# Sending each token to its one expert through slots in DRAM, instead of multiplying it by all eight

## What was changed

Tokens go only to their own expert. Turns 0, 1, 3 and 4 compute the gate of four batches each; the rank of a token at its expert gives its slot. Turns 1 to 6 write the tokens to their slots in a DRAM buffer (64 indirect DMAs of 128 rows, issued by GpSimd). Turns 7 and 8 read the slots back in 16 pieces of 512, multiply each by the matrix of its one expert, add the bias and write the products to a second DRAM buffer. Turns 9 to 15 fetch the products in token order (8 indirect DMAs a turn), mix them with y1 and do the second norm of two batches each; the last two batches follow after the turns. The squared attention's output of batches 0 to 13 waits in a third DRAM buffer. The cosine part of the rotation goes from GpSimd to VectorE. In the first phase the expert matrices are made between the steps, their weights are loaded later on another queue, and the slots are filled with zeros. The loops are written out.

```diff
+    for name, shape in (("disp", (E * CAP, D)), ("ye", (E * CAP, D)), ("park", (LB, NS, D))):
+        t[name] = nc.dram_tensor(name + "_scratch", shape, F32, kind="Internal").ap()
...
     @block.sync
...
         for o in range(2, 6):
             soft.load(Batch(0, o))
+        prep.experts_load()
+        prep.clear_disp()
+        for o in range(6, NB):
+            soft.load(Batch(0, o))
+            soft.store(Batch(0, o - 6))
...
+    GATED = {0: 0, 1: 1, 3: 2, 4: 3}
+    SCATTERED = {1: range(0, 11), 2: range(11, 22), 3: range(22, 32), 4: range(32, 43), 5: range(43, 54), 6: range(54, 64)}
+    EXPERTS = {7: range(0, 8), 8: range(8, 16)}
+    FINALS = {9 + k: (2 * k, 2 * k + 1) for k in range(7)}
+    TAIL = (NB - 2, NB - 1)
...
-    def pe_expert(b, c, half, turn):
-        pe.wait_ge(turn.prior.sem, turn.moved)
-        to = turn.to
-        nc.tensor.matmul(to[:], y1T[b.parity][:, c * P:(c + 1) * P], mexp[:, half * 512:(half + 1) * 512], start=True, stop=True)\
-            .then_inc(passed, 1)
...
+    def pe_made(k):
+        pe.wait_ge(f["takenT"].sem, f["takenT"].by(numbered(k)))
+        to = ring.take(pe, "made", numbered(k))
+        src = takenT[k % 2][:].rearrange("p c d -> p (c d)")
+        for c in range(TT):
+            last = nc.tensor.matmul(to[:, c * D:(c + 1) * D], src[:, c * P:(c + 1) * P], mc[:, k * 512 // CAP, 0, :], start=True, stop=True)
         last.then_inc(passed, 1)
...
-    def dve_expert(b, c, half, turn):
...
+    def dve_mix(l):
+        dve.wait_ge(gathered[l % 2], 16 * TT * (l // 2 + 1))
+        dve.wait_ge(y1_loaded[l % 2], 16 * (l // 2 + 1))
...
+        for c in range(TT):
+            q = l * TT + c
+            nc.vector.scalar_tensor_tensor(out=acc[:, c, :], in0=got[l % 2][:, c, :], scalar=w[:, q:q + 1], in1=y1[l % 2][:, c, :],
+                                           op0=ALU.mult, op1=ALU.add).then_inc(f["acc"].sem, 1)
...
-    def pool_cos(b):
...
+    def dve_cos(b):
+        dve.wait_ge(s["ms"].sem, s["ms"].by(b))
+        nc.vector.tensor_tensor(t1[:], qn[:], rope[:, 0].unsqueeze(2).broadcast_to([P, TT, H2, DA]), ALU.mult).then_inc(s["t1"].sem, 1)
...
+    def pool_scatter(q):
...
+        nc.gpsimd.indirect_dma_start(out=disp, out_offset=bass.IndirectOffsetOnAxis(ap=to_slot[:, q:q + 1], axis=0),
+                                     in_=token[l % RING][:, c, :], in_offset=None, bounds_check=E * CAP - 1,
+                                     oob_is_err=False).then_inc(scattered[j % 2], 16)
+
+    def pool_gather(l, c):
...
+        nc.gpsimd.indirect_dma_start(out=got[l % 2][:, c, :], out_offset=None, in_=ye,
+                                     in_offset=bass.IndirectOffsetOnAxis(ap=from_slot[:, q:q + 1], axis=0), bounds_check=E * CAP - 1,
+                                     oob_is_err=False).then_inc(gathered[l % 2], 16)
...
+    def pool_body(b, zero):
...
+        if turn:
             pool_mask(b, 0, 0, zero)
+            if one is not None:
+                if one == 0:
+                    pool.wait_ge(f["slots"].sem, f["slots"].by(numbered(NB // GB - 1), SLOTS.index("from_slot") + 1))
+                    all_made(pool)
+                pool_gather(one, 0)
+                pool_gather(one, 1)
             pool_mask(b, 0, 1, zero)
+            if one is not None:
+                pool_gather(one, 2)
+                pool_gather(one, 3)
+            scatter(1)
         pool_mask(b, 1, 0, zero)
+        scatter(2)
         pool_mask(b, 1, 1, zero)
+        scatter(2)
+        if one is not None:
+            pool_rstd2(one)
+            pool_gather(other, 0)
+            pool_gather(other, 1)
         pool_mask(b, 2, 0, zero)
+        scatter(1)
+        if one is not None:
+            pool_gather(other, 2)
+            pool_gather(other, 3)
         if more:
             pool_xxn(n)
             pool_res(n)
             pool_newton(n)
+        if one is not None:
+            pool_gain(one)
+        scatter(1)
         pool_mask(b, 2, 1, zero)
-        if more:
-            pool_cos(n)
+        scatter(1)
         pool_mask(b, 3, 0, zero)
+        scatter(2)
+        if one is not None:
+            pool_rstd2(other)
         pool_mask(b, 3, 1, zero)
...
+        scatter(len(qs))
+        if one is not None:
+            pool_gain(other)
...
     def dve_body(b):
...
+        if one is not None:
+            dve_mix(one)
         if more:
+            dve_qkv(n, 0)
+            dve_qkv(n, 1)
...
         if more:
             dve_ms(n)
+        if ls:
+            dve_logits(ls[3])
+            dve_gate(GATED[turn])
+        if one is not None:
+            dve_out(one)
+            dve_mix(other)
         if more:
             dve_qn(n)
             dve_swap(n)
+            dve_cos(n)
```

More of the change, by code:

```diff
@@ L329, in _ @@
         soft.memory_free(pool)
[L330 to L339, removed]
+        prep.disp_cleared(pool)
+        for b in turns:
+            squared.pool_body(b, zero)
+        squared.pool_tail()
     @block.vector
     def _(dve):
-        prep.dve_zero()
         soft.zeros_in(dve)
@@ new lines, in sp_body @@
+    def sp_body(b):
+        turn = b.number
+        if turn + 2 < NB:
+            load_x(b.next(2))
+        if 0 < turn <= TAIL[0]:
+            store_park(b.prev())
+        if turn + 1 in GATED:
+            load_tokens(GATED[turn + 1])
+        if turn in EXPERTS:
+            ks = EXPERTS[turn]
+            if ks[0] == 0:
+                all_scattered()
+                load_taken(0)
+                load_taken(1)
+            for k in ks:
+                if k + 2 < NE:
+                    load_taken(k + 2)
+                store_made(k)
+        if turn in FINALS:
+            one, other = FINALS[turn]
+            if one == 0:
+                all_made(sp)
+            load_final(one)
+            load_final(other)
+            store_out(one)
+            store_out(other)
@@ L1377, in act_body @@
+    def act_body(b):
+        n, turn = b.next(), b.number
+        more = turn + 1 < NB
+        ls = range(GB * GATED[turn], GB * GATED[turn] + GB) if turn in GATED else None
+        ks = EXPERTS.get(turn)
+        if turn:
             act_square(b, 0, 0)
+            if ks:
+                act_takenT(ks[0])
             act_square(b, 0, 1)
-        act_fqT(b, 1, (T("fq1a"), T("fq1b")))
+            if ks:
+                act_takenT(ks[1])
+        if ls:
+            act_y1T(ls[0])
+        act_fqT(b, 1)
@@ new lines, in pool_gain, with scatter @@
+    def pool_gain(l):
+        pool.wait_ge(f["z"].sem, f["z"].by(numbered(l)))
+        if l:
+            pool.wait_ge(f["outs"].sem, f["outs"].by(numbered(l - 1)))
+        nc.gpsimd.tensor_tensor(zg[:], z[:], ln[:, 2, :].unsqueeze(1).broadcast_to([P, TT, D]), ALU.mult).then_inc(f["zg"].sem, 1)
+    def pool_body(b, zero):
+        n, turn = b.next(), b.number
+        more = turn + 1 < NB
+        qs = list(SCATTERED.get(turn, ()))
+        one, other = FINALS.get(turn, (None, None))
+        def scatter(count):
+            for _ in range(min(count, len(qs))):
+                pool_scatter(qs.pop(0))
+        if turn:
+            pool_mask(b, 0, 0, zero)
+            if one is not None:
+                if one == 0:
+                    pool.wait_ge(f["slots"].sem, f["slots"].by(numbered(NB // GB - 1), SLOTS.index("from_slot") + 1))
+                    all_made(pool)
+                pool_gather(one, 0)
+                pool_gather(one, 1)
@@ new lines, in dve_out, with dve_body @@
+    def dve_out(l):
+        dve.wait_ge(f["zg"].sem, f["zg"].by(numbered(l)))
+        if l in TAIL:
+            rest = zo[l % 2]
+            dve.wait_ge(s["zo"].sem, s["zo"].by(numbered(l)))
+        else:
+            rest = parked[l % 2]
+            dve.wait_ge(park_loaded[l % 2], 16 * (l // 2 + 1))
+        if l >= 2:
+            dve.wait_ge(stored[l % 2], 16 * (l // 2))
+        nc.vector.tensor_tensor(outs[l % 2][:], zg[:], rest[:], ALU.add).then_inc(f["outs"].sem, 1)
+    def dve_body(b):
+        n, p, turn = b.next(), b.prev(), b.number
+        more = turn + 1 < NB
+        ls = range(GB * GATED[turn], GB * GATED[turn] + GB) if turn in GATED else None
+        ks = EXPERTS.get(turn)
+        one, other = FINALS.get(turn, (None, None))
+        if turn:
+            dve_residual(p)
@@ L1806, in squared_attention_and_experts @@
[L1806 to L1821 removed]
+        if one is not None:
+            dve_out(other)
```

1072 lines of the change are left out of this document (511 added, 561 removed).

## The program it belongs to

```python
x = x + attn(xn) + ffn(xn)
# attn: 16 heads of 8, RMS norm and rotation of q and k, squared causal scores without softmax
# ffn:  y1 = ln(xn + mha(xn));  y2 = ln(y1 + moe(y1))
def _moe(x, wg, w1, b1, w2, b2):          # S = 8192 tokens, E = 8 experts, cap = S // E = 1024
    gates = softmax(xf @ wg);  idx = argmax(gates)
    mask1 = one_hot(idx, E)
    loc = sum((cumsum(mask1, 0) - 1) * mask1, -1)      # rank of the token at its expert
    keep = loc < cap
    slot = where(keep, idx * cap + loc, E * cap)
    disp = zeros((E * cap, D)).at[slot].set(xf, mode='drop')
    h = einsum('ecd,edf->ecf', disp, w1) + b1
    y = einsum('ecf,efd->ecd', h, w2) + b2
    return where(keep, gate_val * y[min(slot, E * cap - 1)], 0)
```

## The kernel as it stood

| what | value |
|---|---|
| time, median of 3 runs | 919.17 us (918.85 to 920.47) |
| profiled execution: its own time, its span | 917.81 us, 916.1 us |
| busy share of the span: PE, DVE, ACT, POOL | 87%, 81%, 47%, 57% |
| busy from 400 to 600 us: PE, DVE, ACT, POOL | 186.1, 173.8, 86.9, 119.4 us of 200 |
| first 24 us: PE, DVE busy; DMA share | 8.9, 5.1 us; 0.89 |
| last product on PE ends; span ends | 906.7 us; 916.1 us |

### Its profile

How to read it: one execution, slowest core, us unless ns; L and a number is a source line. 1 busy time by engine, 2 the same in 40 slices (tenths; PEclk the granted TensorE clock), 3 DMA queues, 4 the chain that set the end, 5 groups by cost and what they waited for, 6 DMA issues and landing times.

```text
span 916.1 us, 22380 instructions
## 1 busy us (share of the span) xinstructions
PE 794.8 (87%) x8130; PEld 498.4 (54%) x8130; DVE 743.8 (81%) x2009; ACT 433.7 (47%) x929; POOL 522.4 (57%) x698
## 2 busy tenths in 40 slices
PE   3777888785989898989989998989898989989895
PEld 2656656573555465545555555555555645555553
DVE  1488888886698888888888898888888888888775
ACT  3388888833344343434443434444443434343441
POOL 4146676656366564657574655556565557574642
PEclk9799999995899997999999999999997999999998
DMA  9111122102000000000101000000000000000000
GB/s 271 37 32 52 48 58 56 51 24 58 1 13 25 13 25 13 25 12 25 32 6 36 12 25 13 25 12 25 13 25 12 25 13 25 20 17 25 2 13 12
DMA packets 31580, 28.10 MB, mean 31 GB/s; under 512 B 1360, under 2 KB 25968, under 8 KB 31472
## 3 DMA queue, kind: packets, MB, share of 16 engines
q1 hardware_dynamic: 29696, 20.98, 8.5%
q10 hardware_dynamic: 1776, 5.70, 2.0%
HBM read 18.29 MB, written 8.39 MB: 29 GB/s over the span
## 4 chain that ended last, share of the span: by engine, by line
PE 57%; POOL 13%; DVE 11%; issue 10%; ACT 8%; DMA 0%; POOLq 0%; DVEq 0%; ACTq 0%
PE bank L1211 11%; PE bank L1114 10%; POOL t L1450 6%; PE bank L1088 5%; PE bank L1159 5%; PE bank L1139 4%; PE bank L1153 4%; POOL pat L1419 3%; DVE acc L1664 3%; PE bank L1126 2%; DVE ms L1548 2%; PE bank L1169 2%; PE bank L1219 2%; ACT kTm L694 2%; DVE pT L853 2%
## 5 line engine op out<-in xcount | busy, mean ns | idle before, releaser
L1419 POOL TENSOR_SCALAR_AFFINE_SELECT pat<-pat 128x512 f32<-128x512 f32 x256 | 207.1, 834 | 206.1 <-ACT pat L1333 206.0
L1333 ACT ACTIVATE pat<-bank 128x512 f32<-128x512 f32 x256 | 138.8, 593 | 176.1 <-PE bank L1114 173.6
L1664 DVE SCALAR_TENSOR_TENSOR acc<-bank,w,acc 128x128 f32<-128x128 f32 x448 | 156.8, 350 | 24.6 <-PE bank L1211 10.9
L1211 PE MATMUL bank<-mexp,y1T 128*128 128x512 f32 x256 | 158.5, 704 | 8.3 <-DVE acc L1664 8.3
L1114 PE MATMUL bank<-qm,b_kT 32*32 32x512 f32 (+3 forms) x2048 | 145.5, 447 | 13.7 <-ACT pat L1333 12.0
L1211 PEld LDWEIGHTS bank<-mexp,y1T 128*128 128x128 f32 x256 | 43.3, 206 | 73.8 <-issue 32.9
L1351 ACT ACTIVATE zT<-bank 128x128 f32<-128x128 f32 x64 | 17.7, 277 | 131.3 <-PE bank L1159 131.3
L1153 PEld LDWEIGHTS bank<-fqT,state 128*128 128x128 f32 x480 | 64.2, 199 | 28.0 <-issue 27.9
L1159 PE MATMUL bank<-pat,vm 128*32 128x128 f32 x2048 | 70.0, 278 | 0.0
L1139 PEld LDWEIGHTS bank<-qkv,fk 128*128 128x128 f32 x480 | 61.5, 200 | 7.7 <-issue 7.7
L1139 PE MATMUL bank<-qkv,fk 128*128 128x128 f32 x480 | 64.2, 283 | 0.0
(11 more groups left out here) (152 smaller groups left out, 1594.5 us busy)
## 6 DMA issues: line engine op xcount, KB each, us to landing
xs<-x_dram SPq DMA_DIRECT2D x16, 256.0 KB
y_scratch<-y SPq DMA_DIRECT2D x16, 256.0 KB
b_xs<-x_dram SPq DMA_DIRECT2D x16, 256.0 KB, 3.2
b_y<-y_scratch SPq DMA_DIRECT2D x16, 256.0 KB, 2.8
out_dram<-outs SPq DMA_DIRECT2D x16, 256.0 KB, 2.4
w1T<-w1T_dram ACTq DMA_DIRECT2D x4, 512.0 KB, 11.7
w<-w_dram ACTq DMA_DIRECT2D x4, 512.0 KB, 13.2
pack_weights<-pack_weights_dram ACTq DMA_DIRECT2D x1, 634.0 KB, 7.8
```

The source lines that it names most:

```text
L1211: nc.tensor.matmul(to[:], y1T[b.parity][:, c * P:(c + 1) * P], mexp[:, half * 512:(half + 1) * 512], start=True, stop=True)\
L1333: nc.scalar.activation(pat[c % 2][:, g * GA:(g + 1) * GA, :].rearrange("p j q -> p (j q)"), S_BANKS[k][:], ACT.Square, scale=1.0 / DA).the ...
L1419: nc.gpsimd.affine_select(out=heads, in_=heads, compare_op=ALU.is_ge, fill=zero, base=0, pattern=[[0, GA], [1, P]], channel_multiplier=-1) ...
L1664: nc.vector.scalar_tensor_tensor(out=acc[e % 2][:, c, :], in0=src[:, k * D:(k + 1) * D], scalar=w[b.parity][:, c, e:e + 1], in1=prior, op0 ...
```

## On the chip

The edit cost 7.5% of the run time.

| | before | after |
|---|---|---|
| median, four runs of each on one chip | 919.01 us (913.22 to 920.47) | 985.44 us (983.19 to 992.20) |
| ratio to the kernel before | 1 | 1.0748 [1.0678, 1.0817] |
| profiled execution: span, mean granted clock | 916.1 us, 0.931 | 983.2 us, 0.825 |

What follows compares the result with a forecast made beforehand. With dense work gone, the serial chain from projections to the turned q, about 33 us, was to hold a plain turn. Terms of -34, 0, +5, +8 and -12 us gave 919 - 33 = 886 us, range 838 to 938.

Steps and rivals of the forecast that it cites:

- With the dense work out, and gates and scatters in, turns 0 to 6 come to 37.5 us each, 34 us less in all: Turns 0 to 6: dense expert products and weighted sums removed, gates and scatters added, about 37.5 us a turn, -34 us.
- A plain turn is held by a serial chain of about 33 us: Plain second-phase turn: held from the projections through normalisation and rotation to the turned q, about 33 us.
- Gates and scatters: Turns 0 to 6: gates and scatters bring a plain turn of about 33 us to about 37.5 us.
- The first phase gains 12 us: First phase: no wait at its start for expert weights, and the first turn's gate preparation goes, -12 us.
- Turns 9 to 14 cost 43 us each, 5 us more in all: Turns 9 to 14: eight gathers, two norms and a mix between row sums and rotation, about 43 us each, +5 us.
- Two norms one after the other at the end: +8 us: End of the kernel: two norms run one after the other behind the last product, +8 us.
- an indirect DMA's price: GpSimd: 1.0 us for each of 64 scatters and 64 gathers, taken between operations of 0.30 and 1.47 us.
- the expert turns: The two expert turns: they wait for slots to land and end even.
- The other side that was named: GpSimd: indirect DMAs over 2 us delay masks and Newton steps; with DRAM hand-over waits about 945 us; slower 0.25.
- the cosine product on VectorE: Rotation: moving the 3.68 us cosine product, which stands on the chain, from GpSimd to VectorE helps shorten a plain turn.

## Looking back

### Why the prediction was wrong

The kernel after took 985.44 us, 7.5% more than before, where 886 us had been forecast. The main cause is that the work that the change adds to VectorE, GpSimd and TensorE was put at places where another engine waits for it in order, in the first phase, in the turns with a gate, in those with two norms and at the end, while the work that it removes gives back little: with six of the eight experts left out of the kernel before, and nothing added, a turn fell from 43 to 41.0 us. With the added work moved to other places and the expert weights loaded from the start on another queue, the same algorithm took 919.57 us, ratio 1.0006 [0.9976, 1.0037], and with the slot arithmetic moved too 908.57 us, ratio 0.9906 [0.9877, 0.9935].

- **"With the dense work out, and gates and scatters in, turns 0 to 6 come to 37.5 us each, 34 us less in all": measured 43.0 us each, 1.3 us less in all. This step failed, and it carried the sum.** The forecast took 9.7 us of products and 9.4 us of sums out of a turn, let the products that stay keep their price, and gave gates and scatters together 4.5 us a turn. Neither held. Cutting six of the eight experts on both engines in the kernel before gained only 38 us over all sixteen turns, with steady turns of 41.0 us; cutting them on VectorE alone gained 31.5 us. The dense products on TensorE were all but free: without three quarters of their columns the steady turn was 41.0 us, with them 40.7 us. Without them the granted clock fell (0.92 against 0.99 there; 0.75 in a plain turn of the kernel after against 0.96 before), and what stayed took longer, so that TensorE was still busy for 36.8 of 40.4 us. (A smaller slip: these seven turns took 43.2 us each before, not 42.3, so that 37.5 us would have meant 40 us less.)
- **"A plain turn is held by a serial chain of about 33 us": at best 36.1 and 36.5 us.** That is the length of turns without gate, gather or indirect DMA, with the indirect DMAs replaced by plain transfers. The indirect DMAs brought such turns to 38.2 and 40.4 us.
- **Gates and scatters were given 4.5 us a turn on top of the 33 us; the turns with a gate took 44.4 to 46.1 us, and still 43.8 to 44.9 us with no indirect DMA at all.** The change puts the gates of all 16 batches into four turns. They held TensorE for 34.1 us in turns 0 to 4, where a turn of the kernel before spent 2.2 us on its one batch; seven such turns are 15 us, so turns 0 to 6 got 19 us more of TensorE's time for gates than seven turns had before, and the forecast names no such move. With the indirect DMAs replaced by plain transfers TensorE was busy for 37.65 us in a gate turn and for 31.63 us in one without, and idle for 7.1 and 4.5 us. This is read from the traces; no run took the gates' products out. One of the waits was tried: the slot arithmetic stood at the head of the next turn, ahead of features that TensorE waits for, and moving it to the end of its own turn took the ratio from 1.0006 to 0.9906, some 9 us.
- **"The first phase gains 12 us": it lost 21.5 us, by the order of two engines' work.** TensorE made each expert product at the end of its step, and VectorE waited for it at the head of the next, 35.3 us in eight waits. With product and copy inside the step the phase was 20.5 us shorter, and with the weights loaded from the start as well it ended at 175.0 us, 12.5 us earlier than before. The size of the term was right, for an order that the change didn't have; the forecast didn't ask at which place in its step each engine would meet the product.
- **"Turns 9 to 14 cost 43 us each, 5 us more in all": the stretch from turn 9 to the last product cost 28 us more.** Turns 10 to 13 took 46.9 to 48.4 us. VectorE waited 5.4 us for gathered rows with the projections' copy behind the mix, and the norms stood ahead of the normalised q and k. With them moved behind the projections and the rotation the kernel was 29.5 us faster, some 24 us of it in these turns and behind them, and the turns took 42.2 to 44.2 us, about the forecast length.
- **"Two norms one after the other at the end: +8 us": +16.3 us.** Eight gathers at 1.3 us, all behind the last mask, held GpSimd before the first norm's power. With plain transfers in their place the stretch after the last transpose was 20.8 us shorter; issuing four of them earlier gained 2.4 us, for they then held up the last masks, and TensorE waited 2.2 and 2.7 us for those.
- **Right: an indirect DMA's price, and the expert turns.** Forecast 1.0 us of GpSimd for 128 rows, between two operations of other lengths and so partly luck; measured 1.11 us with 0.3 us of issue before it. The expert turns came out 1.8 us longer, forecast even. The other side that was named, masks and Newton steps queueing behind indirect DMAs of over 2 us, exists at 1.11 us each: with all 128 replaced by plain transfers the kernel took 931.3 us, 54 us less, and at 1.0123 [1.0059, 1.0186] still was not faster than before. Its 945 us were also mis-added: half of 128 us on top of 886 us is 950 us.
- **The clock goes with it, but raising it by filler doesn't help.** From 400 to 800 us it fell from 0.95 to 0.83 of the full 2.4 GHz, between its levels of 1.2 and 2.4 GHz; ten products took 2.34 us at the low level and 1.28 us at the high one. Eight products a turn that nobody reads raised it to 0.93, and the execution took 39 us more. The Trainium skill ("TensorE: Matmul & The Clock Gate", Part 1: The HAM clock gate) says that the throttled state is the default and that activity releases it; both traces agree: with no product running, from 961 to 983 us after and from 910 to 916 us before, the granted clock was 0.50. That a busier TensorE is then faster in the end is not so here. What the clock alone cost can't be told from these runs.
- **Not taken back in the kernel after:** the cosine product on VectorE, which was counted as a gain and alone made the kernel before 18 us slower, and the written-out loops. What they cost there stays open.

The kernel before with its eight expert matrices made one a step, instead of all ahead of the first phase's steps, took 905.27 us, ratio 0.9876 [0.9836, 0.9916], and beats both kernels.

### What to carry to other kernels

In a kernel of turns with every engine in order, busy time that is taken out need not come off the turn: here TensorE was busy for 93% of it, and three quarters of VectorE's sums were worth 31.5 us, and three quarters of the columns of TensorE's largest products only 6 us on top. Cut the work alone, on one engine at a time, before building what replaces it. Work that is moved from every turn into a few keeps its price, and the few have to be priced with it. For each piece of added work find the wait just behind it on its own engine and on the engine that reads it; here moving the same pieces, with one set of loads, took 66 us off. A copy that waits at the head of one engine's step for a product from the end of the other's makes both take turns.

### What the runs showed of the hardware

- An indirect DMA of 128 rows held GpSimd for 1.11 us on the mean, with 0.3 us of issue before it, and a scatter landed 2.3 us after its issue. The Trainium skill ("DMA: Bandwidth & Descriptors", Anatomy of one DMA — SWDGE (gpsimd) path) gives about 2.0 us of fixed cost for a DMA of GpSimd, which agrees with the landing; the 1.11 us that GpSimd itself is held are the part that other work queues behind.
- Fewer products on TensorE went with a lower granted clock, and most of what they gave was gone again: with three quarters of the dense columns cut, the dense products' own time in 400 us fell from 89.6 to 38.0 us, but TensorE's busy time only from 372.7 to 352.2 us, and the clock from 0.99 to 0.92.
- A VectorE product-and-sum of 128 columns took 0.35 us with one tensor in PSUM, 0.49 us with both in SBUF in the mixing, and 0.79 us on the mean with both in SBUF where it stood in place of the first sums in the kernel before. What makes the last two differ was not tested.
